# Head norm by 8 columns per unit, output weights split earlier, output products between units and first tokens

### Which function is being tuned?

```python
# linear attention, 16 heads of dk = 32 (L = 256, CHUNK = 64)
q = (q @ fq1_w.T + fq1_b) * (q @ fq2_w.T + fq2_b)
k = (k @ fk1_w.T + fk1_b) * (k @ fk2_w.T + fk2_b)
...
o = (inter + intra).reshape(B, H, L, dk)
o = o * jax.lax.rsqrt(jnp.mean(o * o, axis=-1, keepdims=True) + EPS) * norm_w
o = o.transpose(0, 2, 1, 3).reshape(B, L, D)
return o @ wo.T
...
x = x + attn(layernorm(x))
x = x + ffn(layernorm(x))     # per-token absmax quantisation, gate, up, Hadamard, down
```

### Which lines change?

The squares are summed the other way round: the squares are the stationary side and four columns of the heads matrix the moving side, so that the sums of a unit come out as 128 tokens x 8 columns. Root and reciprocal work on these 8 columns. Eight products per unit with the identity then spread each column back over the 32 rows of its head. A scaled copy of the output by ScalarE goes to SBUF, and VectorE multiplies it with the spread factors from PSUM, one unit later than before. The output weights are cast in unit 1 into other buffers, and their low half is made by GpSimd. The first output product stands inside unit 6, the second between the last sum and the last spread, the third ahead of the first tile's transposes, the fourth behind its first gate product; their banks change, and VectorE's order of statistics, norms and quantisation changes with them.

```diff
-        osq, ort, orr, onorm = (wst[:, 0, 2 * L * r:2 * L * (r + 1)]... for r in range(4))
+        osq, onorm, ocopy = (wst[:, 0, 2 * L * r:2 * L * (r + 1)]... for r in range(3))
+        ort, orr = (wst[:, 0, 6 * L + 64 * r:6 * L + 64 * (r + 1)].rearrange("p (u n) -> p u n", u=8) for r in range(2))
+        awo_w = (knT[1], hT[1])
+        OUT2 = (6, 7, 4, 5)
...
 # GpSimd, behind the low half of awk
+            pool.wait_ge(awo_hi, 1)
+            for c in range(DC):
+                nc.gpsimd.tensor_tensor(awo_w[1][:, c, :], XSRC[3][:, c, :], raw(awo_w[0][:, c, :]), ALU.subtract).then_inc(awo_lo, 1)
...
 # TensorE
             def sum_squares(u):
                 pe.wait_ge(o_sq, u + 1)
-                nc.tensor.matmul(ps[:, 4 + u % 2, L:2 * L], heads_of, osq[:, u % 2, :], start=True, stop=True).then_inc(ss_full, 1)
+                pe.wait_ge(o_copied, u + 1)
+                for q in range(QT):
+                    last = nc.tensor.matmul(ps[:, 4 + u % 2, L + 4 * q:L + 4 * q + 4], osq[:, u % 2, q * P:(q + 1) * P],
+                                            heads_of[:, 0:P:DK], start=True, stop=True)
+                last.then_inc(ss_full, 1)
+            def spread_root(u):
+                pe.wait_ge(o_rec, u + 1)
+                for q in range(QT):
+                    for m in range(4):
+                        last = nc.tensor.matmul(ps[32 * m:32 * m + 32, 4 + u % 2, L + q * P:L + (q + 1) * P],
+                                                orr[:, u, 4 * q + m:4 * q + m + 1].to_broadcast([P, DK]), ident,
+                                                start=True, stop=True)
+                last.then_inc(bc_full, 1)
...
                 lin_out(u)
-            pe.wait_ge(w_lo, 3)
-            out_product(0)
+                if u:
+                    spread_root(u - 1)
+                if u == 6:
+                    pe.wait_ge(k_prod, 8)
+                    out_product(0)
             sum_squares(7)
             out_product(1)
-            out_product(2)
-            out_product(3)
+            spread_root(7)
...
+            out_product(2)
             transpose_tokens(0)
-            pe.wait_ge(x_upd, T4 + 2)
             gates(0, 0)
+            out_product(3)
             transpose_tokens(1)
-            pe.wait_ge(x_upd, 2 * T4)
...
 # ScalarE
                 nc.scalar.activation(osq[:, u % 2, :], ps[:, 4 + u % 2, 0:L], ACT.Square).then_inc(o_sq, 1)
+                nc.scalar.activation(ocopy[:, u % 2, :], ps[:, 4 + u % 2, 0:L], ACT.Copy, scale=nwc[:, 0:1]).then_inc(o_copied, 1)
...
-                nc.scalar.activation(ort[:, u % 2, :], ps[:, 4 + u % 2, L:2 * L], ACT.Sqrt, ...)
+                nc.scalar.activation(ort[:, u, :], ps[:, 4 + u % 2, L:L + 8], ACT.Sqrt, ...)
...
-                if u == 6:
-                    act.wait_ge(fq_full, 8)
-                    weight_high(3, 16 * 4, w0)
+                if u == 1:
+                    act.wait_ge(w_loaded[3], 16 * 4)
+                    act.wait_ge(full, fulls_before(N2))
+                    nc.scalar.copy(awo_w[0], XSRC[3]).then_inc(awo_hi, 1)
                 if u >= 1:
                     root(u - 1)
...
 # VectorE
-                nc.vector.reciprocal(orr[:, u % 2, :], ort[:, u % 2, :]).then_inc(o_rec, 1)
+                nc.vector.reciprocal(orr[:, u, :], ort[:, u, :]).then_inc(o_rec, 1)
...
             def out_norm(u):
-                dve.wait_ge(o_rec, u + 1)
-                nc.vector.scalar_tensor_tensor(out=onorm[:, u % 2, :], in0=ps[:, 4 + u % 2, 0:L], scalar=nwc[:, 0:1],
-                                               in1=orr[:, u % 2, :], op0=ALU.mult, op1=ALU.mult).then_inc(o_norm, 1)
+                dve.wait_ge(o_copied, u + 1)
+                dve.wait_ge(bc_full, u + 1)
+                if u >= 2:
+                    dve.wait_ge(o_lo, u - 1)
+                nc.vector.tensor_tensor(onorm[:, u % 2, :], ps[:, 4 + u % 2, L:2 * L], ocopy[:, u % 2, :], ALU.mult)\
+                    .then_inc(o_norm, 1)
...
+                if u >= 2:
+                    out_norm(u - 2)
                 if u < 7:
                     mask_scores(u + 1)
-                if u == 6:
-                    dve.wait_ge(w_hi, 3)
-                    nc.vector.tensor_tensor(w0[1], XSRC[3], raw(w0[0]), ALU.subtract).then_inc(w_lo, 1)
                 if u >= 1:
                     inverse(u - 1)
-                    out_norm(u - 1)
-                if u >= 2:
-                    out_low(u - 2)
-            out_low(6)
-            inverse(7)
-            out_norm(7)
-            out_low(7)
-            tile_stats(dve, 2, 0, N2)
+                if u >= 3:
+                    out_low(u - 3)
+            out_norm(6)
+            inverse(7)
+            out_low(5)
+            tile_stats(dve, 2, 0, N2)
+            out_norm(7)
+            out_low(6)
+            tile_norm(dve, 2, 0)
+            out_low(7)
...
-            tile_stats(dve, 2, 1, N2)
-            tile_norm(dve, 2, 0)
-            quantise(0)
-            tile_norm(dve, 2, 1)
-            quantised(0)
+            quantise(0)
+            tile_stats(dve, 2, 1, N2)
+            quantised(0)
+            tile_norm(dve, 2, 1)
             quantise(1)
             tile_stats(dve, 2, 2, N2)
             quantised(1)
-            tile_stats(dve, 2, 3, N2)
+            gate_times_up(0, 0)
             tile_norm(dve, 2, 2)
-            gate_times_up(0, 0)
             quantise(2)
             gate_times_up(0, 1)
+            tile_stats(dve, 2, 3, N2)
+            quantised(2)
+            gate_times_up(0, 2)
             tile_norm(dve, 2, 3)
-            quantised(2)
             quantise(3)
-            gate_times_up(0, 2)
+            gate_times_up(0, 3)
             quantised(3)
-            gate_times_up(0, 3)
             sums(0, 0)
```

More of the change, by code:

```diff
@@ L240, in perceiver_layer @@
         o_sq = sem("o_sq")
+        bc_full = sem("bc_full")
+        o_copied = sem("o_copied")
+        awo_hi = sem("awo_hi")
+        awo_lo = sem("awo_lo")
         v1_done = sem("v1_done")
@@ L296, in perceiver_layer @@
         f1q, f1k, prodQ, prodK = (stage[:, 0, r, :].rearrange("p (a n) -> p a n", a=2) for r in range(4))
-        osq, ort, orr, onorm = (wst[:, 0, 2 * L * r:2 * L * (r + 1)].rearrange("p (a n) -> p a n", a=2) for r in range(4))
+        osq, onorm, ocopy = (wst[:, 0, 2 * L * r:2 * L * (r + 1)].rearrange("p (a n) -> p a n", a=2) for r in range(3))
+        ort, orr = (wst[:, 0, 6 * L + 64 * r:6 * L + 64 * (r + 1)].rearrange("p (u n) -> p u n", u=8) for r in range(2))
+        awo_w = (knT[1], hT[1])
+        OUT2 = (6, 7, 4, 5)
         def fulls_before(n):
@@ L367, in tile_stats @@
                     dve.wait_ge(full, fulls_before(n) + t + 1)
-                bank = OUTB[t] if which == 1 else t
+                bank = OUTB[t] if which == 1 else OUT2[t]
                 nc.vector.tensor_tensor(x_sb[:, t, :], x_sb[:, t, :], ps[:, bank, :], ALU.add).then_inc(x_upd, 1)
@@ L698, in sum_squares @@
                 pe.wait_ge(o_sq, u + 1)
-                nc.tensor.matmul(ps[:, 4 + u % 2, L:2 * L], heads_of, osq[:, u % 2, :], start=True, stop=True).then_inc(ss_full, 1)
+                pe.wait_ge(o_copied, u + 1)
[11 more added lines that the diff above has]
+                last.then_inc(bc_full, 1)
             def out_product(m):
                 b = m // QT
+                if m == 0:
+                    pe.wait_ge(awo_lo, DC)
                 for c in range(DC):
@@ L705, in out_product @@
                     for j, (u, v) in enumerate(PASS):
-                        last = nc.tensor.matmul(ps[:, m, :], oT[u][:, c, m * P:(m + 1) * P], w0[v][:, c, :],
+                        last = nc.tensor.matmul(ps[:, OUT2[m], :], oT[u][:, c, m * P:(m + 1) * P], awo_w[v][:, c, :],
                                                 start=(c == 0 and j == 0), stop=(c == DC - 1 and j == 2))
@@ L737, in transpose_tokens @@
                 for c in range(DC):
-                    last = nc.tensor.transpose(bank_b16(4 + t)[:, c * P:(c + 1) * P], hq[:, t, c * P:(c + 1) * P], identb[:, :])
+                    last = nc.tensor.transpose(bank_b16(OUT2[t])[:, c * P:(c + 1) * P], hq[:, t, c * P:(c + 1) * P], identb[:, :])
                 last.then_inc(hqT_full, 1)
@@ L987, in out_square @@
                 nc.scalar.activation(osq[:, u % 2, :], ps[:, 4 + u % 2, 0:L], ACT.Square).then_inc(o_sq, 1)
+                nc.scalar.activation(ocopy[:, u % 2, :], ps[:, 4 + u % 2, 0:L], ACT.Copy, scale=nwc[:, 0:1]).then_inc(o_copied, 1)
             def root(u):
                 act.wait_ge(ss_full, u + 1)
-                nc.scalar.activation(ort[:, u % 2, :], ps[:, 4 + u % 2, L:2 * L], ACT.Sqrt, scale=1.0 / DK, bias=epsc[:, 0:1])\
+                nc.scalar.activation(ort[:, u, :], ps[:, 4 + u % 2, L:L + 8], ACT.Sqrt, scale=1.0 / DK, bias=epsc[:, 0:1])\
                     .then_inc(o_root, 1)
@@ L996, in out_high @@
                 nc.scalar.copy(oT[0][:, u % 4, u // 4 * L:(u // 4 + 1) * L], onorm[:, u % 2, :]).then_inc(o_hi, 1)
```

(6 more changed lines are left out.)

### What did one profiled run look like?

The page is one execution under the profiler, slowest core; times in us unless marked ns, Lnnn a source line. Parts: engine busy times, 40 slices in busy tenths (PEclk is TensorE's granted clock), DMA queues, the critical chain, the costliest instruction groups (busy, mean ns, idle before and its releaser), DMA issues.

```text
span 456.8 us, 5814 instructions
## 1 busy us (share of the span) xinstructions
PE 415.7 (91%) x2288; PEld 326.5 (71%) x2288; DVE 340.9 (75%) x471; ACT 219.9 (48%) x331; POOL 79.5 (17%) x66
## 2 busy tenths in 40 slices
PE   6999999988999999988899999999956787899696
PEld 6888988877788888877788887887644542665573
DVE  5424466969997789968999683227986899999962
ACT  2533365367666335567765612235542352455162
POOL 2640000000000000000600414000000119853900
PEclk8899999999999999999999999999995988999989
DMA  7964045565865557737554300000000000000001
GB/s 263 381 246 169 12 176 197 194 227 209 289 263 184 183 191 283 299 148 291 211 238 139 136 1 0 1 0 1 3 0 1 0 0 1 1 1 25 23 1 47
DMA packets 9243, 57.52 MB, mean 126 GB/s; under 512 B 1024, under 2 KB 1280, under 8 KB 2688
## 3 DMA queue, kind: packets, MB, share of 16 engines
q1 hardware_dynamic: 8064, 48.76, 29.1%
q10 hardware_dynamic: 1152, 8.39, 4.9%
HBM read 56.10 MB, written 1.05 MB: 125 GB/s over the span
## 4 chain that ended last, share of the span: by engine, by line
PE 64%; DVE 25%; ACT 4%; DMA 3%; issue 3%; SPq 1%; POOL 0%; DVEq 0%; ACTq 0%
PE ps L553 20%; PE ps L576 15%; PE ps L327 14%; DVE wst L429 4%; DVE wst L1300 3%; PE ps L599 2%; DVE arena L1121 2%; PE ps L787 2%; DVE wst L428 2%; PE ps L563 2%; DMA wst<-in_xattn_wq 2%; PE ps L768 2%; DVE wt L1184 2%; DVE wst L1364 1%; DMA wst<-in_ffn_down 1%
## 5 line engine op out<-in xcount | busy, mean ns | idle before, releaser
L576 PE MATMUL ps<-arena,pT 128*128 128x512 f32 x408 | 97.8, 394 | 2.5 <-DVE pT L1143 2.5
L852 ACT CAST arena<-stage 128x1024 fp32r<-128x1024 f32 x64 | 64.2, 1049 | 72.5 <-PE ps L553 43.0
L553 PE MATMUL ps<-arena 128*128 128x512 f32 (+1 forms) x432 | 93.4, 378 | 0.0
L553 PEld LDWEIGHTS ps<-arena 128*128 128x128 f32 x432 | 77.8, 188 | 14.9
L576 PEld LDWEIGHTS ps<-arena,pT 128*128 128x128 f32 x408 | 75.2, 188 | 18.2 <-DVE pT L1143 3.3
L327 PE MATMUL ps<-arena 128*128 128x512 f32 x288 | 66.7, 391 | 0.4 <-DVE arena L352 0.4
L327 PEld LDWEIGHTS ps<-arena 128*128 128x128 f32 x288 | 54.1, 189 | 11.8 <-issue 0.7
L352 DVE TENSOR_TENSOR arena<-ps,arena 128x512 fp32r<-128x512 f32 x24 | 16.3, 690 | 46.8 <-ACT arena L346 46.8
L1121 DVE TENSOR_TENSOR arena<-stage,arena 128x1024 fp32r<-128x1024 f32 x32 | 39.7, 1272 | 3.9 <-ACT arena L852 3.9
L1113 DVE TENSOR_TENSOR arena<-stage,arena 128x1024 fp32r<-128x1024 f32 x32 | 37.8, 1221 | 5.0 <-ACT arena L852 5.0
L513 POOL TENSOR_TENSOR arena<-wo_raw,arena 128x512 fp32r<-128x512 f32 x4 | 7.0, 1790 | 185.2 <-ACT arena L943 185.2
(11 more groups left out here) (130 smaller groups left out, 581.0 us busy)
## 6 DMA issues: line engine op xcount, KB each, us to landing
stage<-in_ctxT SPq DMA_DIRECT2D x16, 1024.0 KB, 4.9
stage<-in_ctx SPq DMA_DIRECT2D x16, 1024.0 KB, 4.8
wst<-in_ffn_gate SPq DMA_DIRECT2D x4, 1024.0 KB, 12.4
wst<-in_ffn_up ACTq DMA_DIRECT2D x4, 1024.0 KB, 4.8
wst<-in_ffn_down ACTq DMA_DIRECT2D x4, 1024.0 KB, 5.5
x_sb<-in_x SPq DMA_DIRECT2D x4, 256.0 KB, 3.3
wst<-in_xattn_wq SPq DMA_DIRECT2D x2, 512.0 KB, 7.2
wst<-in_xattn_wk SPq DMA_DIRECT2D x1, 1024.0 KB, 7.2
```

What stands on the lines that cost most here:

```text
L553: last = nc.tensor.matmul(S[s % 2][:, q, 0:n], qT[u][:, c, b * L + q * P:b * L + (q + 1) * P], keys[v][:, c, :], start=(c == 0 and j == 0) ...
L576: last = nc.tensor.matmul(PV[:, q, :], pT[u % 2][m][:, t, q * P:(q + 1) * P], vals, start=(u == 0 and t == 0 and j == 0), stop=(u == CPB a ...
L852: nc.scalar.copy(kv[i % 2][0][:, 2 * s:2 * s + 2, :], KSRC[i % 2][:, 2 * s:2 * s + 2, :]).then_inc(kv_hi, 1)
```

### What were the times without the change?

| what | value |
|---|---|
| median of 3 runs | 459.46 us (458.82 to 459.52) |
| the profiled execution's own time | 458.61 us |
| its span in the profile | 456.8 us |
| TensorE, VectorE, ScalarE, GpSimd busy, share of the span | 91%, 75%, 48%, 17% |
| 311 to 341 us (units 0 to 6): TensorE, VectorE, ScalarE busy of 30 us | 25.88, 27.22, 15.29 us; granted clock 1.00 |
| 341 to 358 us (units 6 and 7, output products): the same, of 17 us | 11.44, 11.08, 6.27 us; granted clock 0.70 |
| 358 to 377 us (layer norm, first gate products): the same, of 19 us | 14.83, 17.52, 8.79 us; granted clock 0.91 |
| first butterfly of tile 0 on VectorE starts | 376.53 us |

### Did it help?

Run time went up by 0.80%.

| | before | after |
|---|---|---|
| median | 459.32 us (458.72 to 459.52, 5 runs) | 462.80 us (462.29 to 464.54, 5 runs) |
| ratio | | 1.0080, 95% interval 1.0059 to 1.0101 |
| profiled span | 456.8 us | 460.6 us |

The kernel became slower by 3.5 us. Both traces can be cut at the same instructions, counted from the feature maps in the first step of the unit loop (311.36 us before, 310.02 us after; what lies ahead of them is not touched by the change; its 1.3 us are there from the first weight loads on, which landed later in the trace before). Step u of that loop holds the feature maps of unit u+2, the scores of u+1, the sums of u-1, the outputs of u and, after the change, the spread of u-1.

What follows compares the result with a forecast made beforehand. TensorE was to bound units at about 4.7 us, VectorE the end. 3 us lost up to unit 6, the maximum about 8 us earlier, some given back, 3.5 to 4 us left: 455.7 us, range 451.5 to 459.5.

Steps and rivals of the forecast that it cites:

- the first tile's maximum: Behind the units: token tile 0's absolute maximum, at 361.79 us before, was put near 353.5 us, about 8 us earlier.
- some of that: Behind the maximum: part given back, as output product 3 between gate products costs 2.7 us or more and VectorE's work stays.
- kept 3.5 to 4 us at the butterflies: Start of the Hadamard transform: 3.5 to 4 us of gain left, kept to the end, which VectorE bounds.
- the output products run at full clock: Behind unit 6: TensorE, no longer idle there, should run its output products at full clock, the first inside unit 6.
- eight small products per unit: Linear attention units: spread products wait ahead of the next feature maps; TensorE bounds a unit at about 3.92 + 0.6 + 0.2 = 4.7 us.
- 3 us lost up to the last scores: Linear attention units: 3 us taken as lost up to unit 6, although late units gain 0.1 us each.
- the wait in front of them: Each unit: the 0.2 us in the 4.7 us sum, beside the spread products waiting for mask, root and reciprocal.
- The mask in that chain: Each unit: the spread products were said to wait for mask, root and reciprocal of the same unit.
- Two early steps: Early units, where no reciprocal was waited for and TensorE took 3.92 us: two lose about 0.8 us each.
- The cast on ScalarE: Unit 1: the output weights' cast, 1.90 us on ScalarE, now stands ahead of the first root.
- The way to the other side that was named: Spread waits longer, units 5.3 us, six lose 3 us more, products between gates eat the rest: 461 us; slower end 0.17.

### Why was the prediction wrong?

**The main cause of the slower time is the new order behind the units: output product 3 between the gate products of the first tile, and VectorE's order that goes with it.** With that order alone put back, the changed kernel took 456.5 us instead of 462.8, and was then faster than the kernel before (ratio 0.9959, interval 0.9935 to 0.9983). With that order alone put into the kernel before, it took 466.7 us instead of 459.7. Put back it gives 5.6 us by the ratios to the kernel before, put in it costs 7.0 us by the medians: either way more than the whole loss of 3.5 us. About two thirds belong to the place of the product (3.8 us of 5.6 came back when only the product was moved), the rest to VectorE's order. A second cause costs nearly as much: the place of the new spread products inside the units. With them moved behind the next feature maps the kernel took 458.0 us, 4.8 us less than the change. Their two intervals overlap, so that the first costs more than the second is not clear of noise; the first is called the main one because it was shown in both directions.

**The step that failed.** The prediction expected the kernel to become 3.5 to 4 us faster. It put the first tile's maximum (the first step of its quantisation) about 8 us earlier, let "some of that" be given back (at least 2.7 us for product 3 on TensorE, and VectorE's work being "not less"), and kept 3.5 to 4 us at the butterflies, the Hadamard transform behind the gates. Counted from the first feature maps of the unit loop, the maximum came 4.8 us earlier and the butterflies 3.7 us later: of the 7.4 us by which the forecast missed there, 3.2 lie ahead of the maximum and 4.2 behind it, where the give-back was 8.4 us instead of about 4. The prediction sized the give-back by the length of the moved product and by the sum of work. What counts is who waits, and what the waiting engine can do meanwhile. VectorE waited 2.76 us in front of its first product with the gates: product 3 no longer stood ahead of the gate products, TensorE worked for only 0.4 us of the 5.5 us before them, and they then ran slowly. It waited 2.80 us in front of the second, behind product 3 itself. It could not use these waits for tile 3's statistics, in the first because they need product 3, in the second because its own order puts them behind; done later between the last products with the gates, they cost another wait of 1.22 us. With product 3 alone put back the three waits were 1.06, 0 and 1.22 us, with VectorE's order put back too there were none. Of 24 us VectorE was busy for 16.1; with the order put back it did 17.0 us of work in 18.

**The clock made it dearer.** The prediction let the output products run at full clock, and in the stretch from 341 to 358 us that came true (granted clock 1.00, 0.70 before). Behind it, TensorE now waited 3.02 us ahead of the first gate products, and these eight took 3.59 us; with the order put back the wait was 1.90 us and the same eight took 1.90 us. The granted clock from the maximum to the butterflies was 0.82 against 1.00: part of the stretch ran at 1.2 instead of 2.4 GHz. The Trainium skill, page "TensorE: Matmul & The Clock Gate", section "What's actually happening", names these two levels and says that an idle array falls to the lower; the two lengths of the same eight products agree. With product 3 alone put back the granted clock was 1.00 as well, and the first of VectorE's waits was 1.70 us shorter, as much as the eight products were. But the clock is not the whole price: in the kernel before it was 0.88, the eight took 3.22 us, and the stretch still took only 14.7 us. No run changed the clock alone.

**The units: mechanism right, size too small.** The prediction said that eight small products per unit, which spread the root back over the heads' rows, would wait for VectorE and ScalarE and hold up the next feature maps, so that TensorE would set the pace of a step (from one unit's feature maps to the next) at 4.7 us; with the cast it took 3 us lost up to the last scores. A late step took 5.09 us and 5.3 us were lost. The spread products themselves were sized well (0.64 us measured, 0.6 estimated); the wait in front of them was put at 0.2 us and measured 0.46, the sums of squares got hardly cheaper (0.61 us against 0.70), and VectorE's 0.41 us norm of an older unit, which stands ahead of the mask, was left out of the chain mask, root, reciprocal, spread. The mask in that chain is not of the same unit, as the prediction had it, but of the unit two further on, and stands in front only by VectorE's order. Two early steps were to lose about 0.8 us each; three lost, 3.1, 2.2 and 1.1 us. The cast on ScalarE was seen but counted too low: it stopped TensorE for 2.10 us, behind which the feature maps took 2.74 us instead of 1.69. Both prices hang on the spread's place in TensorE's order: with the spread one step later a late step took 4.40 us and the kernel 458.0 us; with the cast on GpSimd it took 460.9 us. The Trainium skill, page "PSUM — Partial Sum Buffer", section "Engine vs sequencer instructions", says that matmuls start and complete in program order; the trace agrees, since feature maps that needed nothing from the spread started right behind it and never ahead.

**The head norm as such was not the loss.** With the old head norm in the otherwise changed kernel the time was 463.1 us, no less than the change. The units then gained 3.5 us and by the trace lost them again to two wide reciprocals and to an output product at the lower clock (5.15 us instead of 3.02).

**The way to the other side that was named** (the spread waits longer and the products between the gates eat the rest, 461 us) came nearest to what happened; steps of 5.09 us lay between the 4.7 and the 5.3 us it spoke of, and 462.8 us lay beyond it. It should have had more than the 0.17 given to a slower end, since each of its two halves could be read from the order of instructions in the diff.

**What stays open.** From the first butterfly to the end, the kernels with the new order behind the units took 81.8 us (the change), 81.8 us (in the kernel before), 81.6 us (spread later), 81.6 us (old head norm) and 82.0 us (cast on GpSimd); with product 3 alone put back it was 81.0 us, with the old order 80.3 (the kernel before) and 80.4 us. About 0.66 us of the difference lies in the first butterfly itself: VectorE's part took 1.55 us in the six traces in which GpSimd had begun its own part 0.17 us ahead of it, and 0.89 us in the two in which VectorE began first, those with the old order. Where the rest arises was not isolated. The old order of the end together with the later spread was not run, nor was the reciprocal put ahead of the mask.

### What carries over to other kernels?

When work is moved between two instructions of an engine that works in order, price it by the waits of those who need the second one and by what they could do meanwhile, not by its own length. A product that makes operands for a later stage is worth its place ahead of that stage if the consumer can fill its own waits with them, and if TensorE would otherwise stand idle there. And a small product that waits for another engine belongs behind the next piece of work that does not need it: moving the spread products from ahead of the feature maps to behind them made the kernel 4.8 us faster.

### What did the runs show of the hardware?

- VectorE's reciprocal took 1.75 us on 128 x 256 elements and 0.20 us on 128 x 8, while a multiplication on 128 x 256 took 0.41 us: the wide reciprocal is dear by its columns, the narrow one costs about as little as the operations on 128 x 1 beside it (0.15 to 0.20 us).
- A sum with only 4 moving columns was hardly cheaper than one with 256: 0.61 us for four instructions with a 128 x 128 stationary side each, against 0.70 us for two.
- GpSimd cast 128 x 2048 elements to the high half in 2.29 us, in four instructions, ScalarE in 1.90 us in one. In the trace no other engine waited for GpSimd's cast.
- The same eight gate products took 1.90 us at a granted clock of 1.00 and 3.59 us where TensorE had been busy for 0.4 us of the 5.5 us before them and the granted clock was 0.56.
